# Three edits of the order of work in a cross-attention and expert kernel: the norm operations of chunk 6, an early count, and the norm of the second block

## The chip, the cores and the metric

The kernel runs on one core of a Trainium2 chip. A core has a matrix engine (TensorE, PE in the profile), a vector engine (VectorE, DVE), an activation engine (ScalarE, ACT), a general engine (GpSimd, POOL) and a queue engine that only issues transfers (SyncE, SP). Each works through its own list of instructions in order, and they wait for each other on semaphores. The metric is the time of one execution in microseconds of the device; the median of several runs counts.

## The reference

```python
x = x + attention(layernorm(x), ctx)          # x (4, 1024, 256), ctx (4, 154, 256), 16 heads of 16
#   s = softmax(q k / 4) over the context;  res = s v;  res = res / sqrt(sum(s * s))
x = x + experts(layernorm(x))                 # 8 experts, 256 -> 1024 -> 256, gelu
#   scores = softmax(x Wr); each expert takes its top k = 1024 of the 4096 rows
#   out[idx] += G * (gelu(X_in W1 + b1) W2 + b2)
```

Everything is float32. The top k needs the scores of all rows, so no expert can start before the last row's scores are there.

## The kernel before, in words

**Attention.** The 4096 rows are worked on in eight chunks of 512 rows (four tiles of 128). The code of every engine is written out by hand as a list of twelve slots for each chunk; three slots make a quad of four heads. The flags in `has` say what a chunk carries: chunk 0 is the opening, chunk 6 has no more block to load (`load=False`), chunk 7 carries `spread`, the early start of the routing.

A block passes through this chain. VectorE takes statistics (`first_statistics`), GpSimd turns them into `rstd` and `shift` (`deviations(0, ...)`, four small operations), ScalarE applies them (`first_norm`, L702), TensorE turns the result (`norm_turned`, L1022) and makes the queries (L1035), ScalarE and VectorE split them into `qhi` and `qlo`, TensorE makes products for maxima (L1051) that VectorE reduces (L1523), and the negated maxima and queries are stacked by DMA into `qs`. One chunk later come the scores (L1070), ScalarE's exponentials (L749), GpSimd's squares of them (`squares`, L2021, four for a quad), and TensorE's sums: `weighted(quad, r)` over values (L1084), squares (L1088) and the remainder (L1093), which run one quad behind the scores. The sums are copied (`osb`), turned (`outputs_turned`, L1108), and copied to `ot`. VectorE computes 1/sqrt of the sum of squares in eleven small operations (`rescale`, L1547 to L1558), then comes the product with it, the residual add (L1570) and the statistics of the second norm, then GpSimd's `deviations(1, ...)` (L2001 to L2009) and ScalarE's `second_norm` into `x2n`, which TensorE turns (L1022) and multiplies with the router's weights.

GpSimd's list for a chunk is squares of quads 0, 1, 2 and 3, then `deviations(1, ...)`, where the chunk has one. In chunk 7 everything that belongs to chunk 5's rows and to the turned outputs sits two slots later (`LATE`).

**Early routing in chunk 7.** The rows of the first five chunks (20 tiles, `EARLY`) are routed while chunk 7 runs. VectorE makes their softmax and copies (`early_scores`), TensorE turns them into `spread` (`turn_scores`, L1138), through banks 0, 1 and 2 and then banks 0 and 1 again, so that copies 3 and 4 wait for three spreads to be taken. ScalarE takes spreads 0, 2 and 4, VectorE 1 and 3. `early_count` (L1638) counts over 2560 columns of `spread` on VectorE; its result is read by the first round of the search for each expert's threshold, past 325 us.

**The tail of the attention.** After chunk 7 come the last sums, their turned rows (L1240), fillers that keep TensorE busy (`keep_awake`, L1232, a bf16 product of 512 columns whose result nobody reads), the router products of chunk 6's rows (L1285, L1270), ten fillers, and then the same for chunk 7's rows in two halves (L1299, L1270), whose statistics, norm and rescale VectorE does at L1714 to L1747.

**The opening.** Block 0 is normed by ScalarE and VectorE, two tiles each (`xn_half` tells that VectorE's are there). Block 1 is normed by ScalarE alone, four tiles.

**Experts.** Past 376 us the eight experts run; TensorE is busy nearly all the time.

Of the kernel before, what the change touches and what calls it, by code (L numbers as in the profile page):

```python
# [169 lines left out]
def build_kernel(nc, x_d, ctx_d, wq_d, wk_d, wv_d, bq_d, bk_d, bv_d, wr_d, w1_d, b1_d, w2_d, b2_d,  # L170
# [5 lines left out]
    with ctx:  # L176
# [361 lines left out]
        def _(sp):  # L538
            tally = Tally(sp, per_batch)

            def load_x(g, parity):
                sp.dma_start(xc[:, parity], x_c[g]).then_inc(xc_in[parity], 16)
# [69 lines left out]
            def chunk(b, g, parity, has):  # L612
                if has["spread"]:
                    tally.wait(q_stacked, 16 * 12 * NCH)
                    for landed in ks_in:
                        tally.wait(landed, 16 * 6 * B)
                    load_w1(0)
                    load_w2(0)
                before = tally.n.get("score_full", 0)
                if g + 3 < NCH:  # L620
                    tally.next(xn_ready)
                    load_x(g + 3, 1 - parity)
                if has["finish"]:
                    if has["route"]:
                        tally.next(x1_ready)
                    sp.dma_start(xr[:, :, :], x_c[g - 1]).then_inc(xr_in, 16)
                if has["route"]:
                    sp.dma_start(out_c[g - 2], x1[:, :, :]).then_inc(x1_stored, 16)
                if parity == 0:
                    tally.next(v_staged)  # L630
                    if has["load"]:
                        load_context(b + 1)
                if has["prepare"]:

                    tally.wait(score_full, before)
                    stack_queries(1 - parity)
                tally.add(score_full, 24)
                if has["route"]:
                    tally.next(x2n_ready)
                    sp.dma_start(x2n_c[g - 2], x2n[:, :, :]).then_inc(x2n_stored, 16)  # L640
                if has["prepare"]:
                    if parity == 1:
                        tally.next(kst_ready)
                        for quad in (0, 1):
                            tally.wait(score_full, before + 6 * (quad + 1))
                            stack_keys(quad)
                    stack_maxima(1 - parity)
                    if parity == 1:
                        for quad in (2, 3):
                            tally.wait(score_full, before + 6 * (quad + 1))  # L650
                            stack_keys(quad)
# [26 lines left out]
        def _(act):  # L678
# [29 lines left out]
            def first_norm(parity, t, final=TPC - 1):  # L708
                if t == 0:
                    tally.next(ln1_rstd)  # L710
                normalise(0, t, xn, xc[:, parity], xn_ready, final)
# [113 lines left out]
            for r in range(AHEAD, 4):  # L825
                for at, src in ((0, qhi), (32, qlo), (64, qhi)):
# [7 lines left out]
            act.wait_ge(late_in, 16 * LATE_LOADS)  # L834
            act.activation(cb[:, :], osb[:, 0, :, :].rearrange("p q c -> p (q c)")[:, 0:B_ALL],
                           ACT.Copy)
            for t in range(TPC):
                first_norm(1, t)

            def chunk(b, g, parity, has):  # L840
                for slot in range(3 * NQUAD):
# [33 lines left out]
                    if has["spread"]:  # L875
                        if slot == 2:
                            tally.wait(q_stacked, 16 * 12 * NCH)
                            exponents(0, EARLY)
                        if slot == 7:
                            take_spread(0)  # L880
                            take_spread(2)
                        if slot == 9:
                            take_spread(4)

            every_chunk(tally, chunk)
# [100 lines left out]
        def _(pe):  # L986
# [181 lines left out]
            def chunk(b, g, parity, has):  # L1168
# [5 lines left out]
                for slot in range(3 * NQUAD):  # L1174
# [16 lines left out]
                        maxima()  # L1191
                    if has["prepare"]:
                        if slot == 0:
                            norm_turned()
                        if slot == 1:
                            queries()
# [24 lines left out]
                    if has["spread"]:  # L1221
                        if slot == 6:
                            turn_scores(0, 3)
                        if slot == 8:
                            turn_scores(3, 5)

            every_chunk(tally, chunk)
# [49 lines left out]
            last_squares()  # L1277
            last_outputs(3)

            keep_awake(10, ROUTED[1])  # L1280
            tally.next(x2n_ready)
            pe.wait_ge(exp_done, 24 * NCH)
            for d in range(KD):
# [150 lines left out]
        def _(dve):  # L1434
# [10 lines left out]
            def so_far(*events):  # L1445
                for s in events:
                    tally.wait(s, tally.n.get(s.name, 0))
# [59 lines left out]
                                             bvh[rows, s::2, :], ALU.add)  # L1507
                last.then_inc(v_ready, 1)

            def queries():  # L1510
                so_far(q_stacked)
                for et in range(KD):
                    tally.next(qhi_ready)
                    dve.scalar_tensor_tensor(qlo[:, et, :], MISC[et][:, :], bq[:, et:et + 1],
                                             qhi[:, et, :].bitcast(f32), ALU.add, ALU.subtract)\
                       .then_inc(qlo_ready, 1)
                tally.add(q_stacked, 16 * 12)

            def reduced(first, end, place_values=False, banks=MAXB, groups=GROUPS, behind={}):
                for k in range(first, end):  # L1520
# [123 lines left out]
            dve.memset(negmax[:, :, :, :].rearrange("p t a h -> p (t a h)").bitcast(f32), 0.0)  # L1644
            first_statistics(0)
            dve.wait_ge(ln1_rstd, 1)
            for t in range(HALF, TPC):
                last = dve.tensor_scalar(xn[:, t, :], xc[:, 0, t, :], mv[:, 0, t, 0:1], rstd[:, 0, t:t + 1],
                                         ALU.subtract, ALU.mult)
            last.then_inc(xn_half, 1)  # L1650
            dve.wait_ge(first_in, 16 * FIRST_LOADS)
            keys()
            dve.wait_ge(kst_clear, 1)
# [3 lines left out]
                tally.add(landed, 16 * 6)  # L1657
            for s in range(2):
                masked_keys(1, s)
            queries()  # L1660
            reduced(0, OPENING, banks=MAXB_FIRST, groups=FIRST_GROUPS)
            negated(slice(0, H // 2))
            first_statistics(1)
            reduced(OPENING, OPENING + len(MAXB), groups=FIRST_GROUPS)
# [2 lines left out]
               .then_inc(vrem_const, 1)  # L1667
            dve.wait_ge(vrem_const, 1)
            values()
            reduced(OPENING + len(MAXB), len(FIRST_GROUPS), groups=FIRST_GROUPS)  # L1670
            negated(slice(H // 2, H))

            def chunk(b, g, parity, has):
# [12 lines left out]
                    negated()  # L1686
                if has["spread"]:
                    early_scores()
                if has["finish"]:
                    rescale()  # L1690
                if has["finish"] and not has["load"]:
# [6 lines left out]
                if has["load"] and parity == 0:  # L1698
                    stage_keys()
                    for s in range(2):  # L1700
                        masked_keys(0, s)
                if has["spread"]:
                    early_count()

            def rescaled(rows):

# [284 lines left out]
        def _(pool):  # L1991
# [53 lines left out]

            def chunk(b, g, parity, has):
                for quad in range(NQUAD - 1):
                    squares(quad)
                    if has["load"] and quad == 1:
                        deviations(0, ln1_stats, ln1_rstd, xn_ready)  # L2050
                squares(NQUAD - 1, between=rescaled if has["finish"] and has["load"] else None)
                if has["finish"]:
                    deviations(1, ln2_stats, ln2_rstd, x2n_ready)

            every_chunk(tally, chunk)
            for h in range(2):
                pool.wait_ge(last_stats, h + 1)
                pool.tensor_tensor(veps[:, 1, half(h)], mv[:, 1, half(h), 1], eps[:, half(h)], ALU.add)\
                    .then_inc(pool_step, 1)
                tally.next(pool_step)  # L2060
                so_far(x2n_ready)
                pool.tensor_tensor(rstd[:, 1, half(h)], veps[:, 1, half(h)], minus_half[:, half(h)],
                                   ALU.pow).then_inc(last_rstd, 1)
# [119 lines left out]
```

## Time and profile before

| | |
|---|---|
| median of 3 runs | 765.55 us (763.32 to 766.45) |
| profiled execution, own time | 762.29 us |
| its span in the profile | 760.5 us |
| TensorE busy | 705.8 us, 93% |
| VectorE busy | 599.1 us, 79% |
| GpSimd busy | 406.8 us, 53% |
| ScalarE busy | 395.8 us, 52% |

The durations that the prediction uses come from the profiled execution, whose own time stands beside its span; all times of places ("at 279.67") count from the span's start. Busy shares are averages over phases with different limits: what sets the end of one phase is read from its own rows.

### The profile page before, as it was taken

The numbers are of one execution on the slowest core, as the hardware profiler recorded it, in microseconds if no ns is written. First come the engines' busy times: TensorE is split into PE (matmuls) and PEld (weight loads), VectorE is DVE, ScalarE is ACT, GpSimd is POOL, SyncE is SP. The second block draws the span as 40 slices with busy tenths as digits, with TensorE's granted clock in tenths as the row PEclk, the third lists the DMA queues.
The fourth block names the chain that finished last, engine by engine and source line by source line (L and its number), as shares of the span: only waits on it lengthen the run. The fifth ranks groups of instructions, "written<-read, shape, count | busy, mean of one in ns | idle before, by whom it ended". The sixth has DMA issues, their size and how long they took to land.

```text
span 760.5 us, 13061 instructions
## 1 busy us (share of the span) xinstructions
PE 705.8 (93%) x4040; PEld 478.3 (63%) x4044; DVE 599.1 (79%) x1295; ACT 395.8 (52%) x785; POOL 406.8 (53%) x433
## 2 busy tenths in 40 slices
PE   8899999999999999812899999999999999999996
PEld 4444444544554524511578788787887888878885
DVE  6776878977887885788897978969889698896762
ACT  4657677776768676262272452724526245163440
POOL 1254576666667574321627368285582855827215
PEclk9899999999999999865999999999999999999998
DMA  8554473737254460300316145162351623515214
GB/s 242 135 145 114 106 189 87 193 86 215 83 137 120 118 215 14 133 1 0 112 56 152 22 122 105 47 157 26 118 103 38 169 28 117 104 32 123 27 11 46
DMA packets 58713, 76.93 MB, mean 101 GB/s; under 512 B 7184, under 2 KB 46096, under 8 KB 58640
## 3 DMA queue, kind: packets, MB, share of 16 engines
q1 hardware_dynamic: 45904, 58.85, 27.5%
q0 software_dynamic: 12288, 16.79, 12.8%
q10 hardware_dynamic: 480, 0.79, 0.4%
q8 instruction: 21, 0.34, 0.2%
q14 instruction: 20, 0.16, 0.1%
HBM read 38.12 MB, written 16.78 MB: 72 GB/s over the span
## 4 chain that ended last, share of the span: by engine, by line
PE 82%; DVE 8%; issue 3%; POOL 3%; ACT 1%; DMA 1%; SPq 0%; POOLq 0%; DVEq 0%; ACTq 0%
PE bank L1392 23%; PE bank L1410 15%; PE bank L1415 8%; PE bank L1070 5%; PE bank L1051 5%; PE bank L1088 4%; PE bank L1035 4%; PE bank L1084 3%; PE bank L1093 3%; DVE copies L1783 2%; DVE maxes L1523 2%; PE bank L1371 2%; PE bank L1108 1%; PE bank L1022 1%; POOL sq L2021 1%
## 5 line engine op out<-in xcount | busy, mean ns | idle before, releaser
L1392 PE MATMUL bank<-xt,w1s 128*128 128x512 f32 x768 | 187.3, 398 | 0.0
L1410 PE MATMUL bank<-w2s,hid 128*128 128x512 f32 x512 | 183.9, 402 | 0.0
L2021 POOL TENSOR_TENSOR sq<-ex 128x512 f32<-128x512 f32 x128 | 137.5, 1090 | 82.7 <-ACT ex L749 82.3
L1392 PEld LDWEIGHTS bank<-xt,w1s 128*128 128x128 f32 x768 | 142.2, 188 | 31.2
L1415 PE MATMUL bank<-w2s,hid 128*128 128x256 f32 x512 | 133.3, 281 | 0.0
L963 ACT ACTIVATE hact<-bank,b1c 128x512 f32<-128x512 f32 x128 | 88.4, 690 | 85.0 <-PE bank L1392 85.0
L2126 POOL DMA_INDIRECT out_dram<-y,tok_now x64 | 114.9, 1796 | 14.7 <-issue 11.1
L1523 DVE TENSOR_REDUCE maxes<-bank 128x3 f32<-128x462 f32 (+1 forms) x192 | 101.2, 579 | 18.9 <-PE bank L1051 18.5
L2106 POOL TENSOR_TENSOR carrier<-carrier 128x1 f32<-128x1 f32 x72 | 31.2, 434 | 145.5 <-DVE tok_next L1905 100.4
L1410 PEld LDWEIGHTS bank<-w2s,hid 128*128 128x128 f32 x512 | 94.3, 188 | 17.9
L1415 PEld LDWEIGHTS bank<-w2s,hid 128*128 128x128 f32 x512 | 96.8, 189 | 4.6
L1939 DVE TENSOR_TENSOR hid<-hact,hid 128x512 fp32r<-128x512 f32 x128 | 89.0, 695 | 2.2
L749 ACT ACTIVATE ex<-bank 128x512 f32<-128x512 f32 x128 | 73.2, 593 | 30.7 <-PE bank L1070 30.2
L953 ACT ACTIVATE xt<-bank 128x512 fp32r<-128x512 f32 x32 | 19.0, 599 | 133.3 <-PE bank L1371 133.3
L1953 DVE SCALAR_TENSOR_TENSOR y<-bank,gate_now,y 128x256 f32<-128x256 f32 x64 | 31.0, 484 | 63.3 <-PE bank L1410 63.3
L1935 DVE CAST hid<-hact 128x512 fp32r<-128x512 f32 x128 | 73.1, 571 | 4.5 <-ACT hact L963 3.5
L2116 POOL DMA_INDIRECT xg<-x2n_rows,tok_next x64 | 64.3, 1005 | 19.2 <-issue 18.9
L1051 PE MATMUL bank<-kbd,qhi 128*128 128x462 f32 (+1 forms) x192 | 70.1, 405 | 4.3 <-DVE maxes L1523 3.1
L1070 PE MATMUL bank<-qs,ks 128*128 128x512 f32 x192 | 73.8, 429 | 0.0
L1051 PEld LDWEIGHTS bank<-kbd,qhi 128*128 128x128 f32 x192 | 34.3, 191 | 48.8 <-DVE maxes L1523 41.4
L749 ACT ACTIVATE ex<-bank,cf 128x512 f32<-128x512 f32 x64 | 43.7, 683 | 26.5 <-PE bank L1070 26.5
L1070 PEld LDWEIGHTS bank<-qs,ks 128*128 128x128 f32 x192 | 33.1, 189 | 38.2 <-ACT ex L749 20.6
(210 smaller groups left out, 1021.7 us busy)
## 6 DMA issues: line engine op xcount, KB each, us to landing
w1raw<-w_dram SPq DMA_DIRECT2D x8, 1024.0 KB, 5.3
w2raw<-w_dram SPq DMA_DIRECT2D x8, 1024.0 KB, 5.5
qs<-qhi SPq DMA_DIRECT2D x60, 128.0 KB, 3.3
ks<-kst SPq DMA_DIRECT2D x96, 48.0 KB, 2.0
xc<-x_dram SPq DMA_DIRECT2D x8, 512.0 KB, 3.9
xr<-x_dram SPq DMA_DIRECT2D x8, 512.0 KB, 5.0
out_dram<-x SPq DMA_DIRECT2D x8, 512.0 KB, 5.7
x2n_rows<-x2n SPq DMA_DIRECT2D x8, 512.0 KB, 3.4
```

What stands on the lines that cost most here:

```text
L749: act.activation(ex[:, (quad % 2) * 6 + n, :], SCB[n % 2][:, :], ACT.Exp, scale=scale)\
L963: act.activation(hact[:, k % 4, :], HIDB[k % 4][:, :], ACT.Gelu, bias=b1c[:, k % MT:k % MT + 1]).then_inc(gelu_done, 1)
L1051: pe.matmul(banks[k % len(banks)][:, 0:n * L2], qhi[:, et, t * P:(t + 1) * P], kbd[:, et, j:j + n, :].rearrange("p j n -> p (j n)"), start ...
L1070: pe.matmul(SCB[n % 2][:, :], ks[:, pair, part * P:(part + 1) * P], qs[parity][:, pair, :], start=True, stop=True).then_inc(score_full, 1)
L1392: last = pe.matmul(HIDB[k % 4][:, :], w1s[a][:, at:at + P], xt[b][:, d, h * CT:(h + 1) * CT], start=(i == 0 and d == 0), stop=(i == 2 and ...
L1410: last = pe.matmul(YB[n % 2][:, :].rearrange("p (a d) -> p a d", a=2), hid[0][:, m, n * P:(n + 1) * P], w2s[:, :, m * D:(m + 1) * D], star ...
L1415: pe.matmul(YB[n % 2][:, 0:D], hid[1][:, m, n * P:(n + 1) * P], w2s[:, 0, m * D:(m + 1) * D], start=False, stop=False)
L1523: dve.tensor_reduce(maxes[:, t, et * HPT + j:et * HPT + j + n], banks[k % len(banks)][:, 0:n * L2] .rearrange("p (j n) -> p j n", n=L2), A ...
L1935: step(dve.tensor_copy(hid[0][:, m, cols], hact[:, k % 4, :]))
L1939: dve.tensor_tensor(hid[1][:, m, cols], hact[:, k % 4, :], hid[0][:, m, cols].bitcast(f32), ALU.subtract)\
L2021: pool.tensor_tensor(sq[:, (quad % 2) * 4 + 2 * i + part, :], e, e, ALU.mult)\
L2126: pool.indirect_dma_start(out_d[:, :], bass.IndirectOffsetOnAxis(tok_now[:, n:n + 1], axis=0), y[:, n, :], None, compute_op=ALU.add)\
```

## The change

- GpSimd: chunk 6's `deviations(1, ...)` moves from the end of chunk 6 into the squares of quad 0 of chunk 7, behind the second of the four squares. Chunk 7's stays where it was.
- VectorE: in chunk 7 `early_count` moves from the chunk's end to right behind `early_scores`, ahead of the rescale.
- TensorE turns copies 3 and 4 in slot 7 instead of slot 8, and ScalarE takes spread 4 in slot 8 instead of slot 9.
- TensorE: 15 fillers instead of 10 ahead of the wait for chunk 6's `x2n` (L1285).
- Opening: block 1 is normed by ScalarE and VectorE, two tiles each; TensorE's transposes and SyncE's next load into that buffer also wait for VectorE's half. VectorE reduces the first two maxima between the two `qlo` operations.

```diff
@@ sync, chunk
                     tally.next(xn_ready)
+                    if has["opening"]:
+                        sp.wait_ge(xn_half, 2)
                     load_x(g + 3, 1 - parity)
@@ scalar
-            for t in range(TPC):
-                first_norm(1, t)
+            act.wait_ge(xnT_ready, KD)
+            for t in range(HALF):
+                first_norm(1, t, HALF - 1)
...
-                        if slot == 9:
+                        if slot == 8:
                             take_spread(4)
@@ tensor
                         if slot == 0:
+                            if has["opening"]:
+                                pe.wait_ge(xn_half, 2)
                             norm_turned()
...
-                        if slot == 8:
+                        if slot == 7:
                             turn_scores(3, 5)
...
-            keep_awake(10, ROUTED[1])
+            keep_awake(15, ROUTED[1])
             tally.next(x2n_ready)
@@ vector
-            for t in range(HALF, TPC):
-                last = dve.tensor_scalar(xn[:, t, :], xc[:, 0, t, :], mv[:, 0, t, 0:1], rstd[:, 0, t:t + 1],
-                                         ALU.subtract, ALU.mult)
-            last.then_inc(xn_half, 1)
+            def normalised_half(parity):
+
+                for t in range(HALF, TPC):
+                    last = dve.tensor_scalar(xn[:, t, :], xc[:, parity, t, :], mv[:, 0, t, 0:1],
+                                             rstd[:, 0, t:t + 1], ALU.subtract, ALU.mult)
+                last.then_inc(xn_half, 1)
+
+            normalised_half(0)
...
-            queries()
-            reduced(0, OPENING, banks=MAXB_FIRST, groups=FIRST_GROUPS)
+            queries(range(0, 1))
+            reduced(0, 2, banks=MAXB_FIRST, groups=FIRST_GROUPS)
+            queries(range(1, KD))
+            reduced(2, OPENING, banks=MAXB_FIRST, groups=FIRST_GROUPS)
...
             values()
+            dve.wait_ge(ln1_rstd, 2)
+            normalised_half(1)
...
                 if has["spread"]:
                     early_scores()
+                    early_count()
                 if has["finish"]:
                     rescale()
...
-                if has["spread"]:
-                    early_count()
@@ gpsimd
                 for quad in range(NQUAD - 1):
-                    squares(quad)
+                    squares(quad, between=second_deviations if has["spread"] and quad == 0 else None)
...
-                if has["finish"]:
-                    deviations(1, ln2_stats, ln2_rstd, x2n_ready)
+                if has["finish"] and has["load"]:
+                    second_deviations()
...
             every_chunk(tally, chunk)
+            second_deviations()
```

`second_deviations` is `deviations(1, ln2_stats, ln2_rstd, x2n_ready)`.

## Rows read from the trace of the kernel before

**Rows 1.** The page, the chain of work that ended last, by engine.

```profile
PE 82%; DVE 8%; issue 3%; POOL 3%; ACT 1%; DMA 1%; SPq 0%; POOLq 0%; DVEq 0%; ACTq 0%
```

**Rows 2.** The chain in order of time: start, us, what.

```profile
279.67 1.04 PE bank L1088 x2
```

**Rows 3.** Timelines of GpSimd, VectorE, ScalarE near chunks 6, 7: start, us, operation [idle before].

```profile
265.01 4.18 POOL L2021 TENSOR_TENSOR sq<-ex 128x512 f32<-128x512 f32 x4 [1.65 <-ACT ex L749]
273.47 0.20 POOL L2001 TENSOR_TENSOR minus_mean<-mv,minus_one 128x4 f32<-128x4 f32 x1 [4.28 <-DVE mv L1456]
...
275.14 9.01 POOL L2021 TENSOR_TENSOR sq<-ex 128x512 f32<-128x512 f32 x8
...
237.52 1.96 DVE L1570 TENSOR_TENSOR x<-res,xr 128x1024 f32<-128x1024 f32 x1 [2.14 <-POOL res L2030]
...
270.31 1.23 DVE L1570 TENSOR_TENSOR x<-res,xr 128x1024 f32<-128x1024 f32 x1
...
269.23 1.08 ACT L749 ACTIVATE ex<-bank 128x512 f32<-128x512 f32 x2
...
277.89 1.10 ACT L702 ACTIVATE x2n<-x,shift,rstd 128x256 f32<-128x256 f32 x2
```

**Rows 4.** Timelines of TensorE, ScalarE, VectorE in and behind chunk 7.

```profile
287.92 1.06 PE L1088 MATMUL bank<-sq,cf 128*32 128x512 f32 x8
...
288.70 1.10 ACT L798 ACTIVATE spread<-bank 128x512 f32<-128x512 f32 x2
...
293.69 0.62 ACT L798 ACTIVATE spread<-bank 128x512 f32<-128x512 f32 x1
...
293.85 0.45 DVE L1547 TENSOR_SCALAR ri<-ot 128x64 int32<-128x64 int32 x1 [1.45 <-ACT ot L761]
294.33 0.94 DVE L1549 TENSOR_SCALAR rs<-ri 128x64 int32<-128x64 int32 x1
...
303.52 2.91 DVE L1638 TENSOR_SCALAR_CACHE_REDUCE copies<-spread,cf 128x2560 bf16<-128x2560 f32 x1
...
306.36 0.78 DVE L1714 COPY ot<-bank 128x272 f32<-128x272 f32 x2
```

**Rows 5.** Timelines of TensorE and VectorE in the tail.

```profile
303.48 2.11 PE L1232 MATMUL bank<-cb 128*128 128x512 bf16 x9
307.56 1.09 PE L1285 MATMUL bank<-cf,x2n 128*128 128x128 f32 x8 [1.98 <-ACT x2n L702]
...
309.87 3.46 PE L1270 MATMUL bank<-wr,x2T 128*128 128x32 f32 x16
...
317.40 0.60 PE L1299 MATMUL bank<-cf,x2n 128*128 128x128 f32 x4
...
318.27 1.87 PE L1270 MATMUL bank<-wr,x2T 128*128 128x32 f32 x16
...
316.20 0.74 DVE L1747 TENSOR_SCALAR x2n<-x,mv,rstd 128x256 f32<-128x256 f32 x2 [0.59 <-POOL rstd L2062]
```

**Rows 6.** Transfers issued between 297 and 309: KB, us to landing.

```profile
out_dram<-x SPq DMA_DIRECT2D x1, 512.0 KB, 4.8
```

**Rows 7.** TensorE by stretches: from:to, length, busy (instructions), granted clock, DMA.

```profile
5.50:7.10 1.60, 0.08 (x2) 1.00 0.96 223
...
21.30:23.20 1.90, 0.03 (x1) 0.71 1.05 253
...
305.60:307.60 2.00, 0.04 (x1) 1.00 0.47 165
307.60:313.30 5.70, 5.70 (x29) 0.61 0.28 93
```

**Rows 8.** VectorE's timeline in the opening.

```profile
16.02 0.75 DVE L1514 SCALAR_TENSOR_TENSOR qlo<-bank,bq,qhi 128x512 fp32r<-128x512 f32 x1 [0.97 <-ACT qhi L729]
...
29.56 2.12 DVE L1523 TENSOR_REDUCE maxes<-bank 128x3 f32<-128x462 f32 x4 [1.97 <-PE bank L1051]
```

More of the change, by code:

```diff
@@ L1508, in values, with queries @@
                 last.then_inc(v_ready, 1)
-            def queries():
-                so_far(q_stacked)
-                for et in range(KD):
+            def queries(ets=range(KD)):
+                if 0 in ets:
+                    so_far(q_stacked)
+                for et in ets:
                     tally.next(qhi_ready)
@@ L1516, in queries @@
                        .then_inc(qlo_ready, 1)
-                tally.add(q_stacked, 16 * 12)
+                if KD - 1 in ets:
+                    tally.add(q_stacked, 16 * 12)
             def reduced(first, end, place_values=False, banks=MAXB, groups=GROUPS, behind={}):
@@ L2051, in chunk, with second_deviations @@
                 squares(NQUAD - 1, between=rescaled if has["finish"] and has["load"] else None)
-                if has["finish"]:
-                    deviations(1, ln2_stats, ln2_rstd, x2n_ready)
+                if has["finish"] and has["load"]:
+                    second_deviations()
+            def second_deviations():
+                deviations(1, ln2_stats, ln2_rstd, x2n_ready)
             every_chunk(tally, chunk)
+            second_deviations()
             for h in range(2):
```

## The prediction

> **What bounds the kernel now.** The page comes first: its chain of work that ended last is 82% TensorE [rows 1]. The change touches nothing in the expert phase (from about 376 us on), so the question is only what three places ahead of it give. The chain of waits says which: between chunks 6 and 7 it runs through GpSimd. TensorE's sums over the squares of quad 0 (L1088) end at 280.71 because the fourth square ends at 279.67 [rows 2]. Then the timelines of the engines around that place: GpSimd was done with its squares at 269.19, stood 4.28 us until VectorE had the statistics of the second norm at 273.4, did the norm operations (1.7 us, to 275.19) and only then began chunk 7's squares, eight of them at 1.13 us [rows 3]. Last the tail: TensorE goes from the rows of chunk 6 (L1285, 307.56) through four filler products, the router products (L1270), ten more fillers and the transposes of chunk 7 (L1299), without a pause, with its clock at half (1.2 GHz) for most of it [rows 5, 7]. VectorE was ready for the second pair of those transposes at 316.94, TensorE came at 317.40 [rows 5].
>
> **Norm between the squares.** Squares 0 and 1 of chunk 7 need two exponentials that are there at about 270.3, so they leave the queue behind the norm: 275.19 + 2 x 1.13 = 277.45 is when the fourth square ends, against 279.67, a gain of 2.2. What is queued behind GpSimd's wait in the new place is squares 2 and 3, and TensorE's L1088 waits for them. The new place has a price: squares 0 and 1 now run beside VectorE's multiply and residual add, and the residual add of the chunk before shows what that costs: it took 1.96 beside a square, against 1.23 here with GpSimd idle [rows 3], so the statistics, and with them the norm, come about 0.7 later (bounds 0 and 1.0, one square). 2.2 - 0.7 = 1.5; I take S = 1.4 for this stage, with ends 0.9 and 2.1. The upper end is set by ScalarE, whose second pair of x2n ends at 278.99 [rows 3]: the transposes of slot 5, now at 281.22, can't start earlier than 279.05.
> The Trainium skill (SBUF — State Buffer, "Who interferes with whom") says that a VectorE instruction with two SBUF inputs and a GpSimd instruction that reads SBUF exclude each other for a whole instruction. By it the add would wait for a full square, 1.0, and S would be 1.1.
>
> **Turns of scores 3 and 4 one slot earlier.** They need all of spreads 0 to 2, because they reuse banks 0 and 1. ScalarE ends spread 2 at 289.80, TensorE is through with slot 7 at 288.98 [rows 4]: so TensorE waits 0.8 us that it didn't wait before, and of S only G = 1.4 - 0.85 = 0.55 is left on TensorE from slot 9 on. In return the fifth spread (ScalarE, ends at 294.31 [rows 4]) moves from slot 9 to slot 8: ready turns at 290.86 - S, then two exponentials and one copy that ScalarE has before it in that slot, which gives 293.2 - S = 291.8.
>
> **The early count in front of the rescale.** It takes 2.91 + 0.08 [rows 4] and starts when the fifth spread is there: 291.8 to 294.8. The rescale started at 293.85 [rows 4], so it starts 0.95 later. Queued behind the count are the rescale, the residual and the statistics, and all of the second norm waits for them. The rescale gets part of it back: of its eleven small operations three took 0.94 to 0.98 where the same ones take 0.2 (one is shown) [rows 4], each ending as a square of GpSimd ended. Squares come G earlier and the rescale later, so one of the three goes: -0.7. A second bound is below nothing: with S = 2.1 the count ends at 294.1 and the chain is 0.45 early. I take d = +0.1 for the second norm of chunk 6 rows (bounds -0.6 and +0.6): x2n_ready at 307.65.
> What it frees lies in the tail: the count stood between the statistics (303.6) and the copies of the last rows (306.4) [rows 4], and its 2.9 leave that place. VectorE then reaches the second half of the last rows at 316.94 - 2.9 + 0.1 = 314.1. Late next: the last rescale now runs beside GpSimd's norm operations (303.7 to 305.4), where before GpSimd was idle; two clashes at most, I take one, 0.7 (bounds 0 and 1.4): 314.8. The store of x1 that its residual has to wait for is issued at 302.19 and lands 4.8 later [rows 6], at 307.0, against a residual at 308.7, so it stays hidden with 1.7 to spare.
>
> **Fillers 10 to 15.** TensorE follows the tail only as far as its own chain lets it. From L1285 to the first L1299 took 9.0 us. At full clock the same work is 1.09 for the eight transposes, 4 fillers at 0.234 (0.94), 1.87 for sixteen router products, 10 fillers (2.34), together 6.2 [rows 5]: then TensorE would be at the first L1299 at 313.9, at the second (0.6 for four transposes, 0.47 for two fillers) at 314.95. That meets VectorE's 314.8. So with the clock full the second L1299 moves from 317.40 to 314.9, a gain of 2.5; with the clock low it moves by -d only, for the chain is TensorE's own. Which it is depends on the idle time in front of L1285. It was 1.98, and the granted clock fell behind it [rows 5, 7]. The only other fall near a pause is behind 1.9 idle at 21.3 to 23.2; behind 1.52 idle at 5.5 to 7.05 the clock stayed [rows 7]. New pause: fillers start at 303.48 - 0.55, last 15 x 0.234 = 3.5, end at 306.45; 307.65 - 306.45 = 1.2. That is nearer the pause of 1.52, so I take the full clock. Without the five more it would be 2.4. The fillers themselves cost nothing, the wait for x2n covers them; were it gone they would cost 1.2.
>
> **Opening.** VectorE does maxima 0 and 1 before the second qlo, filling a wait of 0.97 in front of that qlo [rows 8]; the twelve reductions then end about 0.35 earlier, and negmax, for which TensorE waited 1.9 [rows 7], with them. Against it qlo ends 0.7 later, and behind it are ScalarE's six stacking DMAs, the value copy, the constant copy and the copy of negmax, which loses 0.4. I take a gain of 0.2, ends +0.4 (loss) and -1.4 (below). The split norm costs VectorE 0.73 behind the values, in a wait of 1.97 for TensorE's next maxima [rows 8], and takes 1.0 from ScalarE, which isn't bound there: nothing either way; with that cover gone, 0.7. The waits on xn_half 2: half is done by about 28.4, TensorE's transposes are at 30.57 and SP's load of the fourth block at 42.18, both far behind.
>
> **Sum.** Tail 2.5 + opening 0.2 = 2.7. Against the profiled execution's own 762.29 that is 759.6. That execution lies 3.3 below the median of the three runs (765.55), so the same difference is set on the median: 762.8.
>
> **Rivals.**
> (a) The clock falls as before. For: the pause shrinks but the stretch with transposes behind it stays thin in products. Against: the 1.52 row. Then the tail is TensorE's own, its end moves by d = 0.1 later, only the opening stays: 765.5.
> (b) Slower: the count in front of the rescale comes too late. If the gain between the squares doesn't arrive (S near 0), the fifth spread is at 293.2, the count ends at 296.2, the rescale is 2.35 late less 0.7; with a low clock in the tail all 1.7 reach the end, and a low stretch that begins later and covers the last router products (3.46 instead of 1.87) adds up to 1.6: 767.2 to 768.8. It decides when S is under 1.3 and the pause ahead of L1285 leaves the clock low.
> (c) More than forecast: in the opening, too, the clock stays full, since TensorE's pause there shrinks from 1.9 to about 1.55. The nine fillers, 3.6 at the low clock, take 2.1, and the landing of the first maxima becomes the bound: 1.4 more, 761.4; with no clash in the last rescale 760.7.
> (d) The change doesn't do what it says: the two early squares bring nothing because slot 5 waits for something else, and the tail stays as it is: that is (a)'s time.
>
> **How the numbers follow.** Forecast 0.42, (a) with (d) 0.30, (b) 0.12, (c) 0.16. The forecast's own range is 761.7 (no clash, d at its lower end) to 764.0. The range reaches from (c), 761.0, to between (a) and (b), 766.6; about one in ten is left out on each side, mostly (b) above and (c)'s best below. 0.5% of 765.55 is 3.8 us, about what a measurement of this kernel can tell from no change. Faster by that needs (c) or the best of the forecast: 0.18. Slower by that is past (b)'s worst: 0.04. Else 0.78.
>
> **What would show it.** Right: two squares of GpSimd at 270 to 273 and the norm operations behind them; L1088 of chunk 7 over by 278 to 279; a wait of 0.8 at L1138 in slot 7; the count at about 292 to 295; the last copies of rows at 303.7; the second L1299 about 2.5 earlier than now, with a granted clock of 1.00 from 307 on. Wrong: granted clock near 0.6 there and fillers of 0.43, or a rescale that starts past 295.5, or squares that don't come ahead of the norm.

## The result

| | median of the executions | range |
|---|---|---|
| before | 765.29 us (4) | 763.32 to 766.45 |
| after | 757.64 us (4) | 757.30 to 758.25 |

The ratio is 0.9925, 95% interval 0.9897 to 0.9953: faster by 0.75%, where 762.8 us had been forecast and 761.0 was the lower end. Four executions of each turned out to be few. Measured again beside each other, on two more occasions, the ratio was 0.9943 (0.9924 to 0.9961; medians 763.31 and 758.41) and 0.9931 (0.9907 to 0.9956; 763.38 and 758.46). 136 later executions of the kernel before have a median of 762.3 and lie between 759.8 and 766.8; the kernel after has 17 later ones, and with the four of the table the 21 have 758.25 and lie between 756.7 and 761.5. So the gain is about 4 to 5 us, and the first comparison had caught four executions of before from the upper part of a wide spread.

The profiled execution of after took 757.73 us, span 755.9, against 762.29 and 760.5 of before: 4.6 between the spans.

**The profile after.** TensorE's share of the chain is a little less, VectorE's a little more, as [rows 1] showed it before:

```profile
PE 81%; DVE 10%; issue 3%; DMA 2%; POOL 2%; ACT 2%; SPq 1%; DVEq 0%; POOLq 0%; ACTq 0%
```

Between chunks 6 and 7 GpSimd now does two squares ahead of the norm operations, as forecast; they answer to [rows 3]. Columns are start, us, operation, and the idle time before it.

```profile
265.93 2.13 POOL L2035 TENSOR_TENSOR sq<-ex 128x512 f32<-128x512 f32 x2
268.82 3.20 POOL L2035 TENSOR_TENSOR sq<-ex 128x512 f32<-128x512 f32 x2 [0.77 <-ACT ex L751]
273.06 0.20 POOL L2015 TENSOR_TENSOR minus_mean<-mv,minus_one 128x4 f32<-128x4 f32 x1 [1.03 <-DVE mv L1461]
...
274.73 6.84 POOL L2035 TENSOR_TENSOR sq<-ex 128x512 f32<-128x512 f32 x6
```

VectorE in the same stretch and on to the tail, in answer to [rows 3, 4]: the residual add beside a square (1.95 instead of 1.23), the wait for the fifth spread, the count, the rescale behind it, and the copies of the last rows right behind the statistics.

```profile
269.17 1.95 DVE L1577 TENSOR_TENSOR x<-res,xr 128x1024 f32<-128x1024 f32 x1
...
290.71 2.94 DVE L1645 TENSOR_SCALAR_CACHE_REDUCE copies<-spread,cf 128x2560 bf16<-128x2560 f32 x1 [1.96 <-ACT spread L800]
...
293.57 0.33 DVE L1554 TENSOR_SCALAR ri<-ot 128x64 int32<-128x64 int32 x1
...
302.49 0.75 DVE L1728 COPY ot<-bank 128x272 f32<-128x272 f32 x2
303.28 0.22 DVE L1554 TENSOR_SCALAR ri<-ot 128x64 int32<-128x64 int32 x1
...
312.40 0.73 DVE L1761 TENSOR_SCALAR x2n<-x,mv,rstd 128x256 f32<-128x256 f32 x2 [0.59 <-POOL rstd L2081]
```

TensorE, in answer to [rows 2, 4, 5]: the squares of quad 0 over at 277.95, the new wait at the turns, the shorter pause ahead of chunk 6's rows, and the tail at the full rate, 2.32 for ten fillers (the trace has nine of the ten).

```profile
276.29 1.66 PE L1091 MATMUL bank<-sq,cf 128*32 128x512 f32 x8
...
287.39 1.06 PE L1141 MATMUL bank<-cf,copies 128*128 128x128 f32 x8 [0.96 <-ACT spread L800]
...
306.53 1.09 PE L1290 MATMUL bank<-cf,x2n 128*128 128x128 f32 x8 [1.43 <-ACT x2n L704]
307.46 1.03 PE L1237 MATMUL bank<-cb 128*128 128x512 bf16 x4
308.36 1.97 PE L1275 MATMUL bank<-wr,x2T 128*128 128x32 f32 x16
310.17 2.32 PE L1237 MATMUL bank<-cb 128*128 128x512 bf16 x9
...
313.20 0.66 PE L1304 MATMUL bank<-cf,x2n 128*128 128x128 f32 x4
```

**Where the 4.6 stand.** The first key projection of chunk 0 (a fixed point behind the opening) starts at 58.09 before and 56.99 after: 1.1. In what follows "+" marks a time counted from that point, which takes the opening out. First three rows of before, then the same three of after: the key projection, the transposes of slot 5, the copy of the last logits.

```profile
58.09 1.21 PE L999 MATMUL bank<-ctxT,wk 128*128 128x154 f32 x8
...
281.22 1.03 PE L1022 MATMUL bank<-cf,x2n 128*128 128x128 f32 x8
...
320.18 0.19 DVE L1757 COPY logits<-bank 128x32 f32<-128x32 f32 x1 [1.71 <-PE bank L1270]
```

```profile
56.99 1.21 PE L1002 MATMUL bank<-ctxT,wk 128*128 128x154 f32 x8
...
278.61 1.09 PE L1025 MATMUL bank<-cf,x2n 128*128 128x128 f32 x8
...
316.02 0.19 DVE L1771 COPY logits<-bank 128x32 f32<-128x32 f32 x1 [1.71 <-PE bank L1275]
```

The transposes of slot 5 in chunk 7 come at +223.1 before and +221.6 after: 1.5. The rescale starts at +235.8 and +236.6, the copies of the last rows at +248.3 and +245.5, the second L1299 at +259.3 and +256.2, the last logits are copied at +262.1 and +259.0: 3.1. The rest, 0.4, is in how the first gathered rows fall in with the products ahead of the first expert. Behind that the expert phase is the same to 0.1. Of the 1.1, at least part is the draw of two executions: a second profile of the kernel before (e1) has its key projection at 56.97, where after has 56.99.

### The profile page after: what moved, and what is told of

Its sections match the earlier page's. It is cut to its first block, busy times and chain, and to the rows that moved or that the text cites. A ratio compares the mean times of both kernels' runs of the same rounds, so it can differ in the third digit from the quotient of the medians.

```text
span 755.9 us, 13074 instructions
## 1 busy us (share of the span) xinstructions
PE 700.7 (93%) x4045; PEld 476.0 (63%) x4049; DVE 598.2 (79%) x1297; ACT 394.4 (52%) x783; POOL 412.5 (55%) x433
## 4 chain that ended last, share of the span: by engine, by line
PE 81%; DVE 10%; issue 3%; DMA 2%; POOL 2%; ACT 2%; SPq 1%; DVEq 0%; POOLq 0%; ACTq 0%
PE bank L1397 24%; PE bank L1415 16%; PE bank L1420 8%; PE bank L1073 5%; PE bank L1054 5%; PE bank L1091 4%; PE bank L1087 3%; PE bank L1038 3%; PE bank L1096 3%; DVE copies L1797 2%; PE bank L1376 2%; DVE maxes L1530 2%; PE bank L1025 1%; PE bank L1111 1%; DVE bn L1457 1%
## 5 line engine op out<-in xcount | busy, mean ns | idle before, releaser
L2125 POOL TENSOR_TENSOR carrier<-carrier 128x1 f32<-128x1 f32 x72 | 34.4, 477 | 140.4 <-DVE tok_next L1919 100.4
L2135 POOL DMA_INDIRECT xg<-x2n_rows,tok_next x64 | 66.3, 1035 | 19.1 <-issue 18.8
```

## The experiments

The experiments form four groups: e1 to e4, e5 to e8, e9 to e12, e13 to e16. All kernels of a group ran beside the kernel before on one chip, and that kernel has 26 to 35 executions in each group. Every ratio is to the kernel before of the same group, with its 95% interval; the gains in us are between medians.

### e1: the kernel before again

> The kernel before, unchanged, to see how its executions spread and what a second profile of it looks like. The question is where 7.65 us between the medians come from, when the two profiles differ by 4.6. Theory A (the tail's low clock costs more in most executions of the kernel before than in the one profiled): executions from 762 to 767, and a profile that is longer than 760.5 shows the extra time between 307 and 325, with a granted clock under 1 also at the last router products. Theory B (the extra lies in the opening): the extra time stands before chunk 1, by 60 us. Theory C (noise of the whole, no place): the profiles of the two differ by small amounts everywhere.

Median 761.80 (760.00 to 764.21) beside 762.21 of the same kernel, ratio 0.9995 (0.9982 to 1.0009). The profile is of another kind than the first one. Stretches of 4 us, TensorE: from:to, length, busy, granted clock, DMA share, GB/s. First the profile shown ahead of the prediction:

```profile
307.00:311.00 4.00, 3.44 (x18) 0.73 0.39 131
311.00:315.00 4.00, 4.00 (x16) 0.50 0.04 12
315.00:319.00 4.00, 3.95 (x26) 0.92 0.61 207
```

and here:

```profile
307.00:311.00 4.00, 4.00 (x30) 1.00 0.40 133
311.00:315.00 4.00, 1.77 (x11) 1.00 0.33 111
315.00:319.00 4.00, 3.83 (x29) 1.00 0.45 151
```

The clock stayed at 2.4 GHz behind the same pause, and TensorE, being quicker, then stood 2.23 us for VectorE (timeline of TensorE, e1):

```profile
306.41 1.09 PE L1285 MATMUL bank<-cf,x2n 128*128 128x128 f32 x8 [1.98 <-ACT x2n L702]
...
314.59 0.63 PE L1299 MATMUL bank<-cf,x2n 128*128 128x128 f32 x4 [2.23 <-DVE x2n L1747]
...
316.75 1.87 PE L1270 MATMUL bank<-wr,x2T 128*128 128x32 f32 x16
```

So in the kernel before VectorE bounds the tail when the clock is full, and TensorE, 0.4 later, when it is low: the last logits are at +261.7 and +262.1. The two profiles differ in places and not everywhere, so theory C falls: 1.1 in the opening, 0.4 in the tail, and 0.7 the other way behind the tail. But this profile is shorter than the first one, not longer: it says nothing yet of where the executions of 764 to 767 lose their time, and a low clock behind the first pause alone, 0.4, costs too little to make the spread.

### e2: the opening's edits alone

```diff
-            for t in range(TPC):
-                first_norm(1, t)
+            act.wait_ge(xnT_ready, KD)
+            for t in range(HALF):
+                first_norm(1, t, HALF - 1)
...
-            queries()
-            reduced(0, OPENING, banks=MAXB_FIRST, groups=FIRST_GROUPS)
+            queries(range(0, 1))
+            reduced(0, 2, banks=MAXB_FIRST, groups=FIRST_GROUPS)
+            queries(range(1, KD))
+            reduced(2, OPENING, banks=MAXB_FIRST, groups=FIRST_GROUPS)
...
+            dve.wait_ge(ln1_rstd, 2)
+            normalised_half(1)
```

> The kernel before with the opening's edits alone (norm of block 1 on two engines, two maxima between the qlo operations). The prediction's term: 0.2 us faster. The two profiles of before and after differ by 1.1 us at chunk 1, so theory A: 0.5 to 1.1 faster, same spread as before. Theory B: 3 to 4 faster and a spread of about 1 us only, as after has.

763.66 (760.21 to 766.22), ratio 1.0020 (1.0004 to 1.0036): slower, against every theory. Its profile, of an execution of 766.22, shows one way into the upper part of the spread. It is the tail of e1 up to the second pause, and there the clock falls:

```profile
310.14 2.32 PE L1237 MATMUL bank<-cb 128*128 128x512 bf16 x10
314.70 0.63 PE L1304 MATMUL bank<-cf,x2n 128*128 128x128 f32 x4 [2.24 <-DVE x2n L1762]
...
317.70 3.46 PE L1275 MATMUL bank<-wr,x2T 128*128 128x32 f32 x16
320.97 5.16 PE L1237 MATMUL bank<-cb 128*128 128x512 bf16 x12
325.97 1.47 PE L1141 MATMUL bank<-cf,copies 128*128 128x128 f32 x12
```

```profile
311.00:315.00 4.00, 1.76 (x10) 1.00 0.30 102
315.00:319.00 4.00, 3.84 (x19) 0.58 0.47 160
319.00:323.00 4.00, 4.00 (x16) 0.50 0.05 14
```

Both lists stand 0.1 apart up to here, so they can be laid side by side: the last router products take 3.46 instead of 1.87, the twelve fillers behind them 5.16 instead of 2.75, and the turns of the last scores start at 325.97, not at 321.85 as in e1. Less the 0.1 that is 4.0 us on the path, of the 4.7 between the two spans. The fillers, harmless at the full clock, are work that the turns stand behind at the low one.

### e3: five more fillers alone

```diff
-            keep_awake(10, ROUTED[1])
+            keep_awake(15, ROUTED[1])
             tally.next(x2n_ready)
```

> The kernel before with 15 fillers instead of 10 ahead of chunk 6's x2n and nothing else. The pause in front of L1285 shrinks from 1.98 to about 0.9. Theory A: the clock stays full there (granted clock 1.00 from 307 on), but VectorE is ready for the second pair of L1299 only at 316.9, so against the profiled 760.5 only 0.5 us is gained, and against the median of before, whose typical execution has the low clock over more of the tail, 2 to 4 us; its spread shrinks to about 1 us. Theory B or C: within 0.6 of before, spread unchanged.

763.32 (760.60 to 766.44), ratio 1.0015 (1.0000 to 1.0029). The expected gain did not come. The pause ahead of L1285 was 0.90 in the profile and the clock full, but the second pause stayed, 2.23, and the spread with it: 5.8 us wide. The profile, of the fastest execution (760.60), doesn't show where the others lose their time.

### e4: the edits in chunks 6 and 7 without fillers and opening

The kernel after with `keep_awake(10, ...)` and the old opening.

> The edits in chunks 6 and 7 (norm between the squares, turns a slot earlier, count ahead of the rescale) without the five fillers and without the opening's edits. The pause in front of L1285 becomes about 2.5 us. Theory A: the clock falls, TensorE's own chain bounds the tail, so no gain against the profiled 760.5 (within 0.5), and the spread stays 3 to 4 us. Rival: VectorE bounds the tail even so, and 2.7 us are gained.

759.53 (758.73 to 763.63), ratio 0.9968 (0.9952 to 0.9985): 2.7 faster. The rival had it. The pause was 2.51 as expected, the clock stayed full in the profile, and TensorE had no second pause (L1299 at 313.59, VectorE ready at 312.97). Ten of twelve executions lie at 758.7 to 760.7, two at 763.4 and 763.6. Those two have mean granted clocks of 0.962 and 0.966, the others 0.970 or 0.971: low executions occur without a second pause too.

```profile
307.79 1.09 PE L1285 MATMUL bank<-cf,x2n 128*128 128x128 f32 x8 [2.51 <-ACT x2n L702]
308.72 1.03 PE L1232 MATMUL bank<-cb 128*128 128x512 bf16 x4
```

### e5: the kernel after again

> The changed kernel, unchanged, beside the kernel before on one chip, since the first comparison had four executions of each and the kernel before spreads over 4.6 us. Theory A now: VectorE's count left the tail (3.1 us), and with it the second pause of TensorE (2.2 us ahead of L1299), so no execution falls to the low clock at the last router products: 757 to 758.5, a median 4.5 to 5 under that of before (762.2), spread about 1 us. Rival: the gain of 7.65 holds on every chip, median near 754.6. Rival: spread as wide as before's, median within 3.

758.41 (757.21 to 761.50), ratio 0.9943 (0.9924 to 0.9961). 4.9 between the medians: theory A's time, though the spread is 4 us and not 1. The profile has the same places as that of after: logits at +258.9, pause 1.27, no second pause.

### e6: the kernel after with 10 fillers

```diff
-            keep_awake(15, ROUTED[1])
+            keep_awake(10, ROUTED[1])
```

> The changed kernel with 10 fillers instead of 15 ahead of L1285. The pause there grows from 1.43 to 2.5 us. If the fillers matter for the clock, some executions have a low clock from L1285 on, which costs up to 3 us: median 757.6 to 759, with single ones at 760 to 761. If they don't, same as the changed kernel in median and spread.

759.20 (757.33 to 762.62), ratio 0.9949 (0.9929 to 0.9970). Of the expected kind, but the difference to e5 (0.8) is smaller than the two spreads. In its profile the clock fell behind the pause of 2.51, the same pause that left it full in e4: it was 0.64 over 307 to 311 and the four fillers took 1.91. The last logits came at +260.5 instead of +258.9, so 1.6 for that execution, and still 1.6 earlier than in the kernel before.

```profile
305.94 1.54 PE L1290 MATMUL bank<-cf,x2n 128*128 128x128 f32 x8 [2.51 <-ACT x2n L704]
307.27 1.91 PE L1237 MATMUL bank<-cb 128*128 128x512 bf16 x4
```

### e7: the kernel after with the old opening

> The changed kernel with the old opening (block 1 normed by ScalarE alone, both qlo ahead of the maxima). The opening's edits alone came out 1.4 slower in the median than before, and the profiles of the kernel before itself stand at 58.1 and 57.0 at the same place, so the difference in the profiles was the clock's phase. Theory A: within 0.5 of the changed kernel, either way. Rival (the opening gives 0.7 to 1.1, as the two profiles seemed to say): 758.4 to 758.7.

760.01 (758.70 to 761.29), ratio 0.9955 (0.9939 to 0.9972): 1.6 above e5, outside both readings (0.5; 758.4 to 758.7), and of the opposite sign to e2. Of the 1.6, 1.3 stand between the two profiles at the key projection (58.80 and 57.48).

### e8: the kernel after with the count back at the end

```diff
                     early_scores()
-                    early_count()
...
+                if has["spread"]:
+                    early_count()
...
-                        if slot == 8:
+                        if slot == 9:
                             take_spread(4)
...
-                        if slot == 7:
+                        if slot == 8:
                             turn_scores(3, 5)
```

> The changed kernel with the count back at the chunk's end, and the turns and the fifth spread back in slots 8 and 9. Norm between the squares, 15 fillers and opening stay. Theory A: the tail is VectorE's again with the count in it; the rescale starts some 1.5 earlier than in before, so the end is 1.5 earlier than before's (S of the norm edit): median 760.5 to 761, with a spread of 3 to 5 us as before, because TensorE's second pause is back. Rival (the norm edit carries the gain): near the changed kernel's 757.6.

761.49 (759.77 to 763.63), ratio 0.9975 (0.9956 to 0.9994). 3.1 slower than e5: theory A's kind, 0.5 above its band, and the rival falls. The second pause is back (2.23) and the clock fell behind it, 0.54 over 312 to 315; the last logits are at +261.5 against +258.9 in e5.

```profile
312.35 1.09 PE L1304 MATMUL bank<-cf,x2n 128*128 128x128 f32 x4 [2.23 <-DVE x2n L1762]
```

### e9: the kernel after with the norm back at the chunk's end

```diff
-                    squares(quad, between=second_deviations if has["spread"] and quad == 0 else None)
+                    squares(quad)
```

> The changed kernel with GpSimd's norm operations of chunk 6 back at the chunk's end, all else as changed. The prediction's steps say: squares of quad 0 end 2 us later, the turns come later by S = 1.4, the fifth spread at 293.2 instead of 291.8 (in before's time), the count ends at 296.2, the rescale and all behind it are 1.4 late less one clash of 0.7: 0.7 to 1.5 slower than the changed kernel. Rival (the norm edit is not on the path, since the count sets the rescale's start): within 0.3.

759.37 (757.73 to 761.82), ratio 0.9967 (0.9951 to 0.9983), where e12, in the same group but with 19 fillers, has 758.43. The 0.9 between them is inside the expected band and about as large as what two such medians differ by; the trace is clearer. The transposes of slot 5 are at +223.0 (after: +221.6), the rescale at +237.9 (+236.6), the logits at +260.2 (+259.0): 1.2 to 1.4 late, in the expected band.

### e10: the count and the turns alone

The kernel before with the count ahead of the rescale and the turns and the fifth spread one slot earlier.

> The kernel before with the count ahead of the rescale and the turns one slot earlier, nothing else: old norm place, 10 fillers, old opening. Theory A (the count's 2.9 leave VectorE's tail, the rescale starts 2.4 later less one clash): 1 to 2 faster than before. The prediction's rival (b) said that with S near 0 it would be slower, up to 1.7, as TensorE's chain behind x2n is late and bounds the tail. Decides between them.

760.99 (758.86 to 763.67), ratio 0.9979 (0.9960 to 0.9998): 1.1 faster. The rescale starts at +238.0, 2.3 later than before, as rival (b) had it, and chunk 6's x2n is at +251.0, 1.5 later. But the logits are at +260.4, against +261.7 and +262.1, for VectorE's tail is 2.9 shorter, which outweighs the late start (its last norm is ready at +257.5, against +258.8 in e1), and the clock stayed full behind a pause of 2.51.

### e11: 20 fillers in the second place, on the kernel before

```diff
             direct_logits(ROUTED[0], range(TPC)).then_inc(routed, 1)
-            keep_awake(10, ROUTED[1])
+            keep_awake(20, ROUTED[1])
```

> The kernel before with 20 instead of 10 fillers in the second place, between the router products of chunk 6 and L1299. With the clock full they fill TensorE's pause of 2.23 there; with it low they run into the chain (10 more at 0.43 is up to 4.3). Theory A (the pause ahead of L1299 is what lets the clock fall at the last router products in some executions): executions with the clock full come out at 760 to 761 and the extra 2 to 4 us of the others goes, but executions where it fell ahead of L1285 get 2 to 4 slower: a split in two groups. Rival (the fillers there don't matter): as before in median and spread.

762.07 (760.66 to 765.03), ratio 0.9997 (0.9980 to 1.0014). The split came as expected: eight executions at 760.7 to 762.3 and four at 763.9 to 765.0. The four have the lowest mean clocks of the twelve (0.964 to 0.966), and the profile is of one of them: the clock fell behind the pause ahead of L1285, the twenty fillers took 5.75, TensorE was at the first L1299 at 318.36 with VectorE ready at 315.27. There filling the second pause costs, 2.2 at the last logits against before; that it pays where the clock is full no profile shows, and the median doesn't move.

### e12: the kernel after with 19 fillers

> The changed kernel with 19 fillers ahead of L1285: the pause shrinks from 1.3 to 0.5, a try at a version better than both. Theory A: the clock's falls there become rarer still, median 0 to 0.8 under the changed kernel's, spread narrower. Rival (the clock's falls that are left stand in other places): the same as the changed kernel. If the fillers run past x2n's arrival, up to 0.5 slower.

758.43 (757.40 to 759.42, six executions), ratio 0.9947 (0.9927 to 0.9967). A pause of 0.57. Not better than the kernel after (0.9943 and 0.9931): nothing shows that more than fifteen help.

### e13, e14: the two halves of the opening

e13 is the kernel after with block 1 normed by ScalarE alone, e14 with both qlo ahead of the first maxima.

> The changed kernel with block 1 normed by ScalarE alone again; the order of the two qlo and the first maxima stays as changed. Tells which half of the opening carries what the old opening cost (1.6). Reading A, from the row of TensorE waiting 1.9 for negmax: the qlo order carries it, so this is within 0.4 of the changed kernel. Reading B: ScalarE's four tiles (2.1 us) hold up the first exponentials, so this is 0.6 to 1.6 slower.

> The changed kernel with both qlo ahead of the maxima again; the norm of block 1 stays on two engines. Reading A: 0.4 to 1.2 slower than the changed kernel. Reading B: within 0.4. If both this and the run before it are within 0.4, the opening's 1.6 was the clock's luck, as e2's loss of 1.4 was.

759.04 (757.42 to 763.75) and 759.66 (757.73 to 760.28), both with the ratio 0.9949 (0.9930 to 0.9969), beside 758.46 of the kernel after (e16). Neither reading can be kept: 0.6 and 1.2 are within what two such medians differ by. What can be said comes from the traces. The key projection of chunk 0 starts at 57.7 on average in the eight profiles with the whole old opening (56.5 to 58.8) and at 57.0 in the eight with the whole new one (56.2 to 59.0). The difference of 0.6 is smaller than either range, and the same kernel moves by more from one execution to the next: 58.09 and 56.97 in two profiles of the kernel before. So what the opening's edits are worth stays open. The pause that they were to shorten, TensorE's in front of the negmax transposes, is 1.90 in 17 of the 18 profiles, with the old opening and with the new.

### e15: the norm's new place alone

> The kernel before with GpSimd's norm operations of chunk 6 between the squares, and nothing else. The prediction gave this stage 1.4 us (S), all of which reaches the rescale here, since neither the turns nor the count moved: 0.8 to 1.5 faster than before, with the same spread, because both pauses of TensorE in the tail are there. Rival: under 0.4, it is worth something only together with the count.

762.56 (759.43 to 768.89), ratio 1.0003 (0.9976 to 1.0030). Not faster in the median, though its mechanism is there to the last tenth: the transposes at +221.6, the rescale at +234.3, 1.5 earlier than before, VectorE ready for the last pair at +257.4 instead of +258.9. In the profile the clock fell behind the pause ahead of L1285, the ten fillers took 4.45 (3.55 in before), and the logits were at +262.3 in spite of it: in this execution the tail took back what the stage gave.

### e16: the kernel after a third time

> The changed kernel once more, as the measure for the two kernels of the opening on the same chip: 757.2 to 761.5, median 758 to 758.6.

758.46 (756.70 to 759.69, six executions), ratio 0.9931 (0.9907 to 0.9956). As expected.

## Why the prediction was wrong

The direction was right and so were the stages' mechanisms; the time was not: 2.7 forecast, 4.6 between the two profiles, 4 to 5 with many executions, 7.65 in the first comparison.

**Norm between the squares: right.** S was 1.4; measured from the key projection it is 1.5, in all the profiles with the new place. The price beside VectorE's add was put at 0.7 and was 0.72. The Trainium skill (SBUF — State Buffer, "Who interferes with whom") has such an add and a square exclude each other for a whole instruction, which had been read as 1.0 and S = 1.1; the trace agrees with the exclusion, and the wait was only for what was left of the square.

**The turns one slot earlier: right.** The wait for spread 2 is 0.96 (0.8 forecast), and 0.46 of S was left on TensorE at slot 9 (0.55).

**The count ahead of the rescale: right.** In before's time the fifth spread ends at 291.8, as forecast, the rescale starts at 294.7 (294.8) and chunk 6's x2n is +0.1 late (d = +0.1). One of the three slow operations of the rescale went. e9 and e10 show the other side: without the norm's new place it starts 1.4 later still. The two edits add up on VectorE: its last norm is ready at +258.8 in e1, +257.4 with the norm's place alone (e15), +257.5 with the count and turns alone (e10), +256.1 with both.

**The tail: 0.6 too small, in two terms.** The second L1299 moved by 3.1 instead of 2.5. On VectorE's side one clash with GpSimd's norm operations was taken, 0.7, with 0 as the lower bound; none of the eleven operations was slow (the row at 303.28 is the first). But TensorE's own chain had been put at 314.95, which would have been the bound even without the clash. That sum added the busy times, 6.2 from L1285 to the first L1299 and 1.07 from there to the second; in the rows of after the operations overlap, and from start to start it is 0.93, 0.90, 1.81 and 2.16, together 5.8, and then 0.87.

**The clock ahead of L1285: right result, but not for the reason given.** It stayed full, with a pause of 1.43 (1.2 forecast). The forecast took the length of the pause to decide. It doesn't alone: the clock stayed full behind 1.98 in e1 and behind 2.51 in e4 and e10, and fell behind 1.98 in the first profile, 1.99 in e11 and e15, 2.51 in e6. So one profile of the kernel before showed one of two outcomes.

**The step that failed: "the same difference is set on the median".** The sum took the profiled execution from 762.29 to 759.6, and that was then carried to the median of three, 3.3 higher. The 136 later executions show what was wrong with it: the profiled execution was an ordinary one (their median is 762.3), the three were from the upper part, and the changed kernel has no such distance (profiled 757.73, median 757.64). Of the 5.2 between 762.8 and 757.64 this step makes 3.3. The other 1.9 are what the sum lacks between the two traces: 0.6 in the tail, 0.9 in the opening (1.1 instead of 0.2), 0.4 at the first gathered rows. Only the first of the three is tied to the change; the other two are no larger than what two profiles of the kernel before differ by in the same places (1.1 and 0.7).

**What is left open: the low executions.** The tail of the kernel before was profiled in three kinds: clock full (e1), low behind the first pause (its first trace, 0.4 more), low behind the second pause (e2, which has the same tail, 4.0 more at the turns). With the mean granted clock of an execution at 0.9705 or more the medians are 760.7 (34 executions) and 757.9 (16), 2.8 apart, near what the tail's traces give; over all they are 4 apart. So the rest of the gain lies with executions of a lower mean clock, which the kernel after has fewer of. Which pause makes them isn't shown. The counts under 0.9665:

| kernels | first pause, ahead of L1285 | second, ahead of the first L1299 | under 0.9665 |
|---|---|---|---|
| before, e2, e15 | 1.97 to 1.99 | 2.2 where the clock is full | 63 of 160 |
| e11 | 1.99 | 20 fillers in it | 4 of 12 |
| e3, e8 | 0.90 | 2.23 | 1 of 24 |
| e4, e6, e10 | 2.51 | none | 3 of 36 |
| after, e7, e9, e12 to e14 | 0.57 to 1.44 | none | 0 of 72 |

A low mean goes with the late count together with the first pause of 1.98, not with the second pause alone. And the mean covers the opening and the search for the thresholds as well: the profiles of e6 and e8, where the clock fell in the tail, have 0.970 and 0.969, and e3 has a median of 763.3 with one of twelve under the mark. Only the profiled executions have a trace.

**The opening: not settled.** 0.2 was forecast from the chain of negmax; the profiles give 0.6 on average with ranges wider than that, the medians gave 1.4 slower once (e2) and 1.6 faster once (e7).

**The rivals.** (a) The low clock that it names came in one profile of the kernel with ten fillers (e6), and even there the tail ended 1.6 earlier than before's, since the low stretch was shorter than in the first trace (router products 2.29, not 3.46). (b) was tried in part by e10: the lateness came as priced, 2.3 at the rescale, and still the kernel was 1.1 faster; (b) also wants a low clock behind the pause, and e10's profile had it full, so the case of both together was not seen. (c) named the right side for the wrong place: in after's opening TensorE had the same 1.90 pause ahead of the negmax transposes, and the granted clock over 23 to 25 was 0.50, not full.

## What to carry to other kernels

A pause of the matrix engine can cost twice, once as waiting and once by a low clock behind it (e2); so the work to take off the path in a serial tail is that of the engine the matrix engine waits for (e8, e10). That fillers in a pause pay by themselves wasn't seen here: nothing in e3 and e11, and 0.8 between e5 and e6, less than their spreads. Where executions of one kernel differ by more than the effect, one profile is one draw: take two or three of the kernel before, do the sum for each kind, and compare a profiled execution with a profiled execution rather than with the median of three others. Chain lengths are read from start to start; busy times of pipelined work add up to more. And times counted from a fixed point behind a noisy opening tell stage effects to 0.1 us, where medians of twelve executions tell 1.

## What the runs showed of the hardware that was not expected

- The same pause of 1.98 us ahead of L1285, with the same instructions around it, left the clock full in one execution of the kernel before and low in another. Of ten profiles that have a pause of 1.98 or more in this tail, six show a clock under 1.00 behind it and ahead of the turns; of the eight whose longest is 1.44 at most, none does.
- Once low, it stayed so in e2 over sixteen router products and twelve fillers, 8.6 us of TensorE work that takes 4.6 in e1; in e6 it was full again after the four fillers and part of the router products (2.29 for sixteen, 1.97 at full clock).
- The count with its accumulated sum took 2.94 beside two squares of GpSimd (2.04 for both, their usual time) and 2.91 without: neither slowed the other, whereas the two-input add took 1.95 instead of 1.23.
